# Choosing two experts of eight per token: a sort and a search per token in place of twelve operations over all tokens

### What is the reference?

```python
xn = _layernorm(x, axis=-1)
x = x + attention(xn, ...) + experts(xn, ...)

def experts(xf, Wg, bg, W1, W2):
    logits = xf @ Wg.T + bg                                   # 8 per token
    top_gates, top_idx = jax.lax.top_k(logits, 2)
    top_gates = jax.nn.softmax(top_gates, axis=-1)
    h = gelu(jnp.einsum('nd,erd->enr', xf, W1))
    eout = SCALING * jnp.einsum('enr,edr->ned', h, W2)
    sel = jnp.take_along_axis(eout, top_idx[:, :, None], axis=1)
    return jnp.sum(top_gates[:, :, None] * sel, axis=1)
```

### What does the change do?

VectorE's `max` gives the eight logits of one token in falling order, and `max_index` gives the places of these eight values; each is issued once per token of the partition, so eight times per group. The difference of second and first logit is one operation on 8 elements, and two comparisons of the places with the numbers 0 to 7 make the two selections. ScalarE's exponential now covers 8 elements per partition instead of 64, and waits for the difference, which comes after the searches. GpSimd computes the first weight as 1 / (1 + exp(difference)) and the second as the exponential times it, then multiplies each into its selection and adds the two: six operations, as before. The constant tie is replaced by the expert numbers.

```diff
--- before.py
+++ after.py
@@ -56,14 +55,14 @@
 FREE = DIM - 1
 
 NORM_STEPS = 10
-TOP_STEPS = 12
+TOP_STEPS = 4
 GATE_STEPS = 5
 
 
 def constants():
     c = np.zeros((P, C_ALL), np.float32)
     c[:, C_IDENT:C_IDENT + P] = np.eye(P)
-    c[:, C_TIE:C_TIE + GW] = np.tile(np.arange(EXPERTS, 0, -1), GROUP)
+    c[:, C_EXPERT:C_EXPERT + GW] = np.tile(np.arange(EXPERTS), GROUP)
     c[0::PARTS, C_EDGE] = NEVER
     c[PARTS - 1::PARTS, C_EDGE + 1] = NEVER
     for i, value in enumerate(NORM_CONSTANTS):
@@ -142,15 +141,14 @@
         halo_hi, halo_lo = (spread_gates[:, part, 0:HALO * P].bitcast(f32r).rearrange("p (j n) -> p j n", n=P)
                             for part in range(2))
         logit = [sb(f"logit{b}", [P, GROUP, EXPERTS]) for b in range(2)]
-        g_top = sb("g_top", [P, 4, GROUP])
-        g_dif = sb("g_dif", [P, GW])
-        g_tmp = sb("g_tmp", [P, GW])
+        g_sorted = sb("g_sorted", [P, GROUP, EXPERTS])
+        g_place = sb("g_place", [P, GROUP, EXPERTS], mybir.dt.uint32)
+        g_dif = sb("g_dif", [P, GROUP])
         g_sel1 = sb("g_sel1", [P, GW])
         g_sel2 = sb("g_sel2", [P, GW])
-        g_exp = sb("g_exp", [P, GW])
-        g_sum = sb("g_sum", [P, GROUP])
-        g_w = sb("g_w", [P, GW])
-        g_tree = sb("g_tree", [P, GROUP, EXPERTS // 2])
+        g_exp = sb("g_exp", [P, GROUP])
+        g_first = sb("g_first", [P, GROUP])
+        g_second = sb("g_second", [P, GROUP])
         gates = sb("gates", [P, P])
         gT = sb("gT", [GW, P])
         gates_dram = nc.dram_tensor("gates_dram", (EXPERTS, GROUP * P), f32, kind="Internal").ap()
@@ -394,19 +393,17 @@
                 def by_token(a):
                     return spread(a, [EXPERTS, GROUP], [1, EXPERTS])
 
-                four, weight = g_tree[:], by_token(g_w[:])
                 pool.wait_ge(s_gexp, n + 1)
+                op(g_first[:], g_exp[:], minus_one, ALU.subtract)
+                op(g_first[:], g_first[:], minus_one, ALU.pow)
+                op(g_second[:], g_exp[:], g_first[:], ALU.mult)
                 pool.wait_ge(s_top, TOP_STEPS * (n + 1))
-                op(g_w[:], g_exp[:], g_sel1[:], ALU.mult)
-                op(four, weight[:, :, 0:4], weight[:, :, 4:8], ALU.add)
-                op(four[:, :, 0:2], four[:, :, 0:2], four[:, :, 2:4], ALU.add)
-                op(g_sum[:], four[:, :, 0], four[:, :, 1], ALU.add)
-                op(g_sum[:], g_sum[:], minus_one, ALU.pow)
+                for sel, weight in ((g_sel1, g_first), (g_sel2, g_second)):
+                    op(by_token(sel[:]), by_token(sel[:]), spread(weight[:, 0:1], [1, GROUP], [0, EXPERTS]), ALU.mult)
                 if past(n, 1):
                     pool.wait_ge(s_gT, n)
-                nc.gpsimd.tensor_tensor(spread(gates[:, 0:1], [1, GROUP], [GROUP, EXPERTS]), weight,
-                                        spread(g_sum[:, 0:1], [1, GROUP], [0, EXPERTS]), ALU.mult)\
-                    .then_inc(s_gate, 1)
+                nc.gpsimd.tensor_tensor(spread(gates[:, 0:1], [1, GROUP], [GROUP, EXPERTS]), by_token(g_sel1[:]),
+                                        by_token(g_sel2[:]), ALU.add).then_inc(s_gate, 1)
                 assert step[0] == GATE_STEPS
 
             def probabilities(t, h):
@@ -693,41 +690,27 @@
 
             def choose(n):
 
-
-                step = [0]
-
-                def done(ins):
-                    step[0] += 1
-                    ins.then_inc(s_top, 1)
-                    dve.wait_ge(s_top, TOP_STEPS * n + step[0])
-
-                def each(i):
-                    return spread(g_top[:, i, 0:1], [1, GROUP], [0, EXPERTS])
-
                 def by_token(a):
                     return spread(a, [EXPERTS, GROUP], [1, EXPERTS])
 
                 dve.wait_ge(s_qkv_sb, projected(n, GROUP - 1))
+                for j in range(GROUP):
+                    last = nc.vector.max(g_sorted[:, j, :], logit[n % 2][:, j, :])
+                last.then_inc(s_sorted, 1)
                 if past(n, 1):
                     dve.wait_ge(s_gexp, n)
-                done(nc.vector.tensor_reduce(g_top[:, 0, :], logit[n % 2][:], AX, ALU.max))
-                done(nc.vector.tensor_tensor(by_token(g_dif[:]), logit[n % 2][:], each(0), ALU.subtract))
+                dve.wait_ge(s_sorted, n + 1)
+                for j in range(GROUP):
+                    last = nc.vector.max_index(g_place[:, j, :], g_sorted[:, j, :], logit[n % 2][:, j, :])
+                last.then_inc(s_top, 1)
+                nc.vector.tensor_tensor(g_dif[:], g_sorted[:, :, 1], g_sorted[:, :, 0], ALU.subtract).then_inc(s_top, 1)
                 if past(n, 1):
                     dve.wait_ge(s_gate, n)
-
-                done(nc.vector.scalar_tensor_tensor(g_tmp[:], g_dif[:], 0.0, tie, ALU.is_equal, ALU.mult))
-                done(nc.vector.tensor_reduce(g_top[:, 1, :], by_token(g_tmp[:]), AX, ALU.max))
-                done(nc.vector.tensor_tensor(by_token(g_sel1[:]), by_token(g_tmp[:]), each(1), ALU.is_equal))
-
-                done(nc.vector.scalar_tensor_tensor(g_sel2[:], g_sel1[:], TAKEN, g_dif[:], ALU.mult, ALU.add))
-                done(nc.vector.tensor_reduce(g_top[:, 2, :], by_token(g_sel2[:]), AX, ALU.max))
-                done(nc.vector.tensor_tensor(by_token(g_tmp[:]), by_token(g_sel2[:]), each(2), ALU.is_equal))
-                done(nc.vector.tensor_tensor(g_tmp[:], g_tmp[:], tie, ALU.mult))
-                done(nc.vector.tensor_reduce(g_top[:, 3, :], by_token(g_tmp[:]), AX, ALU.max))
-                done(nc.vector.tensor_tensor(by_token(g_sel2[:]), by_token(g_tmp[:]), each(3), ALU.is_equal))
-                step[0] += 1
-                nc.vector.tensor_tensor(g_sel1[:], g_sel1[:], g_sel2[:], ALU.add).then_inc(s_top, 1)
-                assert step[0] == TOP_STEPS
+                dve.wait_ge(s_top, TOP_STEPS * n + 1)
+                for k, sel in enumerate((g_sel1, g_sel2)):
+                    nc.vector.tensor_tensor(by_token(sel[:]), by_token(expert),
+                                            spread(g_place[:, 0, k:k + 1], [EXPERTS, GROUP], [0, EXPERTS]),
+                                            ALU.is_equal).then_inc(s_top, 1)
 
             def products(t, h):
 
```

More of the change, by code:

```diff
@@ L44 @@
 C_IDENT = 0
-C_TIE = C_IDENT + P
-C_EDGE = C_TIE + GW
+C_EXPERT = C_IDENT + P
+C_EDGE = C_EXPERT + GW
 C_NORM = C_EDGE + 2
@@ L50 @@
 NEVER = -1e30
-TAKEN = -3e38
 W_ALL = 3 * DIM + EXPERTS
@@ L190, in attention_and_experts @@
         ident = const_sb[:, C_IDENT:C_IDENT + P]
-        tie = const_sb[:, C_TIE:C_TIE + GW]
+        expert = const_sb[:, C_EXPERT:C_EXPERT + GW]
         edge = [const_sb[:, C_EDGE:C_EDGE + 1], const_sb[:, C_EDGE + 1:C_EDGE + 2]]
@@ L224, in attention_and_experts @@
         s_qkv_sb = sem("s_qkv_sb")
+        s_sorted = sem("s_sorted")
         s_top = sem("s_top")
```

### Where does the old version spend its time?

One profiled execution on the slowest core, in us unless ns is written; L12 is line 12 of the kernel. 1 busy time (PEld: TensorE's weight loads), 2 busy tenths in 40 slices (PEclk: granted clock), 3 DMA queues, 4 the chain that ended last, 5 costly groups with the idle time before them and its releaser, 6 DMA issues.

```text
span 285.8 us, 5077 instructions
## 1 busy us (share of the span) xinstructions
PE 258.2 (90%) x1848; PEld 239.4 (84%) x1848; DVE 260.1 (91%) x348; ACT 171.1 (60%) x431; POOL 212.2 (74%) x246
## 2 busy tenths in 40 slices
PE   2878888886879999999999999999999999999685
PEld 2877678875779989998899889988999899899585
DVE  3669789989999999999999999999999999899992
ACT  1088874983637956596667964795476544834200
POOL 1874416969799999969997999767977699739610
PEclk9979799999999999999999999999999999999979
DMA  7744529200930391049102850257016800390101
GB/s 228 187 144 150 149 42 211 47 0 24 198 78 3 121 219 35 0 129 220 24 3 79 183 112 2 78 141 156 0 70 141 164 2 0 130 226 20 73 0 75
DMA packets 13796, 27.64 MB, mean 97 GB/s; under 512 B 1102, under 2 KB 3148, under 8 KB 13772
## 3 DMA queue, kind: packets, MB, share of 16 engines
q1 hardware_dynamic: 12108, 25.82, 36.6%
q10 hardware_dynamic: 1664, 1.50, 2.1%
HBM read 22.87 MB, written 4.46 MB: 96 GB/s over the span
## 4 chain that ended last, share of the span: by engine, by line
PE 24%; POOL 23%; DVE 22%; DMA 16%; issue 7%; ACT 4%; SPq 1%; POOLq 0%; DVEq 0%
POOL hid L426 14%; DMA spread_gates<-gates_dram 11%; PE chain L1052 7%; DVE prod L749 5%; PE front L1020 5%; PE ybank L998 5%; DVE qbank L758 4%; DVE prod L814 4%; DMA gates_dram<-gT 3%; POOL g_sum L391 3%; DMA prod<-in_x_dram 2%; PE front L939 2%; PE chain L1020 2%; POOL X L382 2%; DVE group_st L666 2%
## 5 line engine op out<-in xcount | busy, mean ns | idle before, releaser
L426 POOL TENSOR_TENSOR hid<-hid,spread_gates 128x512 f32<-128x512 f32 x64 | 84.8, 1360 | 17.7 <-DMA spread_gates<-gates_dram 17.6
L814 DVE TENSOR_TENSOR prod<-sc,KV 128x3584 f32<-128x3584 f32 (+1 forms) x22 | 63.9, 2929 | 1.6 <-POOL sc L415 1.6
L749 DVE TENSOR_TENSOR prod<-qbank,KV 128x3584 f32<-128x3584 f32 x16 | 62.1, 3886 | 2.9 <-ACT qbank L551 1.6
L998 PEld LDWEIGHTS ybank<-w_sb,hid 128*128 128x128 f32 x512 | 59.7, 192 | 0.7
L1052 PE MATMUL chain<-const_sb,prod 128*128 128x128 f32 x448 | 53.4, 278 | 7.1 <-DVE prod L814 7.0
L998 PE MATMUL ybank<-w_sb,hid 128*128 128x128 f32 x512 | 59.7, 275 | 0.0
L1052 PEld LDWEIGHTS chain<-const_sb,prod 128*128 128x128 f32 x448 | 51.0, 144 | 9.6 <-issue 4.3
L415 POOL TENSOR_TENSOR sc<-sc,srec 128x448 f32<-128x448 f32 x16 | 27.0, 1692 | 11.2 <-DVE srec L806 11.2
L566 ACT ACTIVATE oT_sb<-chain 128x512 f32<-128x512 f32 x16 | 9.6, 598 | 41.8 <-PE chain L1052 41.8
L536 ACT ACTIVATE hid<-front 128x512 f32<-128x512 f32 x48 | 28.1, 598 | 6.8 <-PE front L1020 3.7
L758 DVE TENSOR_REDUCE qbank<-prod 128x448 f32<-128x3584 f32 x8 | 31.2, 3894 | 0.2
(11 more groups left out here) (137 smaller groups left out, 527.9 us busy)
## 6 DMA issues: line engine op xcount, KB each, us to landing
spread_gates<-gates_dram SPq DMA_DIRECT2D x32, 512.0 KB, 8.6
X<-in_x_dram SPq DMA_DIRECT2D x8, 512.0 KB, 3.6
out_dram<-X SPq DMA_DIRECT2D x7, 512.0 KB, 2.7
out_dram<-X SPq DMA_DIRECT2D x2, 256.0 KB, 2.1
prod<-in_x_dram SPq DMA_DIRECT2D x2, 168.0 KB, 5.6
prod<-in_w_dram ACTq DMA_DIRECT2D x1, 256.0 KB, 6.2
prod<-in_w_end_dram ACTq DMA_DIRECT2D x1, 256.0 KB, 7.0
w_sb<-in_w_dram ACTq DMA_DIRECT2D x1, 256.0 KB, 8.3
```

Of the source, the lines that this page charges most:

```text
L426: nc.gpsimd.tensor_tensor(hid[:, i, :], hid[:, i, :], spread_gates[:, m, h * HD:(h + 1) * HD], ALU.mult).then_inc(s_hidg, 1)
L749: nc.vector.tensor_tensor(spread(prod[h][:, 0, 0:1], [DIM, WINDOW], [WINDOW * DIM, HALF], [1, DIM]), spread(qbank[h][:, 0:1], [0, WINDOW], ...
L814: last = nc.vector.tensor_tensor(spread(prod[h][:, 0, first * DIM:first * DIM + 1], [HD, WINDOW], [HEAD_DIM, pairs], [1, HEAD_DIM]), sprea ...
L998: last = nc.tensor.matmul(ybank[h][:, j * DIM:(j + 1) * DIM], hid[:, h * CHUNKS + m, j * P:(j + 1) * P], w2_sb[:, m, :], start=False, stop ...
```

### How fast was the old version?

| | before |
|---|---|
| time, median of 3 | 287.55 us |
| profiled execution, its own time | 287.63 us |
| its span | 285.8 us |
| TensorE matmuls busy | 258.2 us (90%) |
| VectorE busy | 260.1 us (91%), 348 instructions |
| GpSimd busy | 212.2 us (74%) |
| ScalarE busy | 171.1 us (60%) |
| granted TensorE clock, mean | 0.98 of full speed |

### What was expected?

TensorE was taken to set the steady pace, so only early waits for VectorE count: some 1.5 us in the first group plus 0.3 us in two further choices, about 1.5 to 2 us gained, giving 286.0 us, range 282.8 to 290.0.

### What happened to the run time?

Run time went up by 1.2%.

The kernel got slower: 290.85 us median of 4 runs (289.26 to 292.04) against 287.3 us of the kernel before measured with it (286.54 to 287.66), ratio 1.012 with a 95% interval of 1.0077 to 1.0163. The profiled execution took 289.26 us with a span of 287.5 us, 1.7 us more than the span before. It is the fastest of the four, so the trace shows less of the loss than the median does. The prediction was 286.0 us with a range up to 290.0.

The account below looks back on a forecast made before the run.

Parts of the forecast that it names:

- The cost of sort and search: VectorE's choice in each group: eight sorts 0.65 us, eight searches 1.3 us, the waits included 2.7 us, 0.3 us less than before.
- The rival named for the other side: A search costs 0.4 us or more: choice about 5 us, VectorE's 1.7 us lead gone, about 292 us; chance of slower 0.20.
- Nothing to gain in the steady turns: In the steady part TensorE sets the pace with VectorE 1.7 us ahead, so 0.3 us less a group buys nothing.
- That TensorE waits for VectorE only in the first groups: TensorE's waits for VectorE were placed only in the first groups, 2.69 and 0.76 us.
- GpSimd's weighing: GpSimd's forming of the expert weights was to keep its length, one power and a few small operations.
- The choice of the first turn: First group, beside GpSimd's multiplying: fewer operations with two SBUF operands collide less often, saving some 1.5 us of a 5.5 us stretch.
- about 1.5 to 2 us of TensorE's 3.45 us of early waits go: First groups: some 1.5 us from the first choice and 0.3 us in each of two further early choices shorten TensorE's waits.

### Why was the prediction wrong?

The main cause of the loss: TensorE waits for the gates of the third group, the weights of its chosen experts, and these hang on a chain that the change does not shorten but lengthens at its head. VectorE's saved time only makes TensorE wait longer for them, 4.73 us instead of 2.06, and behind that wait its granted clock falls to 1.2 GHz. With the difference computed ahead of the searches and 36 transposes without use put into the idle stretch, the changed kernel took 287.88 us instead of 290.85, ratio 1.0015 (0.9972 to 1.0058) to the kernel before.

**The cost of sort and search: right, and the saving larger than said.** The prediction had 0.65 us for eight sorts, 1.3 us for eight searches, and 2.7 us for the choice, 0.3 less than before. Measured were 0.64 us, about 1.1 us, and 2.36 us against 2.97 in a steady turn, 0.6 us less. The rival named for the other side, a search of 0.4 us or more, didn't come about: a load and a search take 0.14 us.

**Nothing to gain in the steady turns: right.** TensorE was said to set the pace there. From the attention turning at about 103 us to the one at about 249 us pass 145.75 us before and 145.78 us after, though the choice takes 0.6 us less in each turn. That TensorE waits for VectorE only in the first groups was not right: two more such waits lie in the last turns, 2.73 and 0.80 us, and the change left 2.77 and 0.53 us of them. GpSimd's weighing was said to keep its length, and did, 3.35 us for the third group before and after.

**The choice of the first turn: right in kind.** It runs beside GpSimd's products, near 55 us, and was to save some 1.5 us there; it went from 5.75 to 3.7 us.

**The step that failed: "about 1.5 to 2 us of TensorE's 3.45 us of early waits go", taken as time won.** The faster choices on VectorE were to shorten TensorE's first waits for it, and the kernel was to end earlier by as much. The waits went, 2.69 and 0.76 us to 0.73 us for something else and none. But TensorE's next wait is for the third group's gates, and GpSimd forms these only behind its product with the second group's gates, which have come through DRAM; no VectorE work lies in that chain between 27.2 us and the gates. The gates came at 86.97 us, not earlier than the 86.34 before, so TensorE's 2.0 us became idle time: 4.73 us in place of 2.06. A wait of an engine is worth only what the next wait behind it allows, and the trace of the kernel before shows that next wait, 2.06 us for GpSimd's gates.

**What was left out, one: the clock.** Behind 4.73 us without work the projections started every 0.33 us instead of every 0.18, and the way to the next attention turning took 17.51 us instead of 16.32, in a second profile of the same kernel 18.62. With 36 transposes in that stretch it took 16.32 us again, and 16.31 with the early difference as well, so it is the idle stretch that makes the clock fall, and the price is 1.2 to 2.3 us. The times bear it out where the difference is early: 290.2 us (289.69 to 290.99) without the filling, 287.88 (285.50 to 288.72) with it. Filling in the kernel before, with 14 transposes, which idled 2.06 us there at full clock, changed nothing: ratio 0.9992 (0.9962 to 1.0022). The Trainium skill (TensorE: Matmul & The Clock Gate, The HAM clock gate) says that the array's clock falls back to 1.2 GHz when TensorE has been idle; these traces agree, with a granted clock of 0.50 and 0.33 against 0.18 us a projection behind the 4.73 us.

**What was left out, two: the place of the difference.** On the way to the gates ScalarE's exponential waits for the difference of the two largest logits. It had been the second of twelve operations and now stood behind all searches, so in the very first choice, near 25 us, where ScalarE had nothing else to do and everything behind it waits, the exponential started 1.96 us after the first operation instead of 0.51. That is 1.45 us at the head of the chain that ends in the gates. With the difference ahead of the searches the exponential starts 0.93 us after the first sort, and TensorE's wait for ScalarE's copies of the halo falls from 3.49 to 2.46 us.

Together this is 1.45 us from the late difference and 1.2 to 2.3 us from the clock, 2.6 to 3.8 us, less 0.35 us won on the way from the exponential to the gates in one profile and 0.38 lost in the other; measured were 3.55 us by the medians, and 3.44 when both kernels were measured again. That these agree is in part luck, since single executions of the changed kernel differ by up to 2.8 us (289.26 to 292.04).

**What stays open.** By their traces, putting the difference first should give 1.0 us alone and filling the stretch 1.2 us or more alone; the medians moved by 0.65 and 0.5 us, and by 3.0 us for both. The traces show where other time goes. The profile of both edits is 4.7 us shorter than that of the filling alone (283.8 against 288.5 us): 1.29 us because the first sort starts earlier, though both kernels are the same up to there, 1.07 from the earlier exponential, 0.94 between the exponential and the gates, and 1.39 behind the next attention turning, nearly all of it behind the last. The 0.94 us go with the clock near 30 us, behind TensorE's wait for the halo. It fell to half there in both profiles of the kernel before and in all three with the late difference. With the difference first it fell in one profile of three, and in the two in which it stayed full the way from the exponential to the gates took 58.9 us instead of 59.8. Whether the early difference makes that fall rarer, or whether the medians only scatter by it, no run told. A slower VectorE in the first turn, 1.41 us of memsets with the difference first, left TensorE 3.33 us without work and did not keep the clock full, so that coming later would have saved the time is not shown either.

### What carries over to other kernels?

Before counting a wait as gain, look at the next wait of the same engine and ask whether what it waits for also comes earlier; here the gates hung on a chain through DRAM and GpSimd, in which VectorE's only part was the first choice at its head. When an operation is exchanged for a faster one, keep the order of its results: the one that another engine waits for goes out first, even if the whole takes less time. And when TensorE comes early to a long wait, look at its granted clock behind it, and give it something to do there if the clock falls: the idle time was free, the half clock behind it was not. Where the clock had not fallen, filling gained nothing.

### What did the runs show of the hardware?

- Sort and search of eight values on VectorE are short: eight sorts in 0.64 us, so 0.08 us each, and 0.14 us for a load with its search, on 128 partitions with 8 elements. Beside GpSimd's products, in the choice of the first turn, these kept their steady pace, and only the operations with two inputs in SBUF were stretched: the difference took 0.49 us instead of 0.17, and the pair of comparisons 1.51 us instead of 0.39.
- How long TensorE had idled does not tell the clock's price by itself. Ahead of the third group's gates 4.73 us idle cost 1.19 us, 4.61 cost 2.30, 4.56 cost 2.38 and 3.33 cost 1.54, and 2.06 us or less cost nothing. But near 30 us, in the kernel before, the granted clock was 0.50 from 31.20 to 34.20 us though TensorE had idled only 2.09 us ahead of 29.67; behind 2.46, 2.42 and 2.41 us in the kernels with the difference first it fell once and stayed full twice.
- A memset of 48 elements per partition took 59 ns in a row of 24 (1.41 us), which made the delay that they were to give 0.9 us shorter than planned.
